# A second attention in transposed form: Q and K projected with features on partitions

**Trace summary.** One profiled execution on the slowest core, in us unless ns is written; L12 is line 12 of the kernel. 1 busy time (PEld: TensorE's weight loads), 2 busy tenths in 40 slices (PEclk: granted clock), 3 DMA queues, 4 the chain that ended last, 5 costly groups with the idle time before them and its releaser, 6 DMA issues.

```text
span 138.8 us, 2440 instructions; the slowest of 8 cores (135.5 to 138.8 us)
## 1 busy us (share of the span) xinstructions
PE 119.3 (86%) x869; PEld 81.0 (58%) x869; DVE 67.8 (49%) x157; ACT 56.5 (41%) x169; POOL 51.2 (37%) x61
## 2 busy tenths in 40 slices
PE   7999984998896999999699769799987799959970
PEld 2354642354553689999265447476755477649950
DVE  5012367436025322214916799999997542222231
ACT  3003442435119462225132344886675765522110
POOL 0000496099902660000319766876685000010001
PEclk9999999599999999999999999999999999999996
DMA  3999999999949850000000000000000000000001
GB/s 67 270 265 304 346 348 358 273 295 348 347 176 322 241 198 5 5 0 0 0 0 0 5 0 0 2 0 5 0 0 2 7 0 0 0 0 5 0 0 38
DMA packets 2316, 14.69 MB, mean 106 GB/s; under 512 B 256, under 2 KB 512, under 8 KB 1280
## 3 DMA queue, kind: packets, MB, share of 16 engines
q1 hardware_dynamic: 2160, 14.01, 32.1%
q10 hardware_dynamic: 144, 0.52, 1.4%
HBM read 14.40 MB, written 0.13 MB: 105 GB/s over the span
## 4 chain that ended last, share of the span: by engine, by line
PE 50%; DVE 22%; issue 16%; POOL 6%; ACT 3%; POOLq 0%; DVEq 0%; ACTq 0%
PE psum L446 8%; PE psum L303 6%; PE psum L351 5%; PE psum L368 4%; PE psum L541 4%; PE psum L458 3%; PE psum L432 3%; PE psum L333 3%; DVE roped L873 3%; PE psum L320 2%; DVE probs L894 2%; DVE minus_max L887 2%; POOL rms_inverse L987 2%; PE psum L528 2%; POOL ln_rstd L954 2%
## 5 line engine op out<-in xcount | busy, mean ns | idle before, releaser
L954 POOL TENSOR_TENSOR ln_rstd<-ln_var_eps,minus_half 128x1 f32<-128x1 f32 x6 | 3.3, 550 | 50.0 <-DVE ln_var_eps L796 50.0
L937 POOL TENSOR_TENSOR down_tree<-down_tree 128x512 f32<-128x512 f32 x12 | 14.9, 1265 | 0.2
L708 ACT ACTIVATE probs<-psum,minus_max 128x128 f32<-128x128 f32 x32 | 11.3, 369 | 8.0 <-DVE minus_max L887 4.7
L303 PE MATMUL psum<-zeros 128*128 128x512 bf16 x43 | 13.1, 460 | 1.0 <-DVE zeros L909 1.0
L976 POOL TENSOR_TENSOR rope_sin_part<-qkv_rows,sin_weighted 128x192 f32<-128x192 f32 x16 | 11.3, 728 | 3.8 <-ACT qkv_rows L682 3.8
L471 PE MATMUL psum<-w_qkv,x_t_layer 128*128 128x384 f32 x32 | 12.3, 506 | 0.3 <-ACT squares L688 0.2
L626 ACT ACTIVATE weights_t<-psum,minus_threshold 128x384 f32<-128x384 f32 (+1 forms) x16 | 8.0, 550 | 10.3 <-PE psum L351 10.3
L987 POOL TENSOR_TENSOR rms_inverse<-rms_inverse,minus_half 128x6 f32<-128x6 f32 x8 | 11.4, 1420 | 0.7
L774 DVE TENSOR_SCALAR weights_t<-psum 128x384 f32<-128x384 f32 (+1 forms) x16 | 7.6, 518 | 8.1 <-PE psum L351 8.1
L446 PE MATMUL psum<-x_t_hadamard,ug 128*128 128x192 f32 x64 | 11.4, 326 | 0.0
L446 PEld LDWEIGHTS psum<-x_t_hadamard,ug 128*128 128x128 f32 x64 | 10.7, 190 | 0.7 <-issue 0.4
(11 more groups left out here) (110 smaller groups left out, 229.0 us busy)
## 6 DMA issues: line engine op xcount, KB each, us to landing
w_qkv<-in_qkv SPq DMA_DIRECT2D x2, 1536.0 KB, 24.0
ug<-in_ug SPq DMA_DIRECT2D x2, 1024.0 KB, 15.6
w_out<-in_wout SPq DMA_DIRECT2D x1, 2048.0 KB, 31.6
ug<-in_ug SPq DMA_DIRECT2D x1, 2048.0 KB, 11.9
down_tree<-in_down SPq DMA_DIRECT2D x1, 1024.0 KB, 12.3
down<-in_down SPq DMA_DIRECT2D x1, 1024.0 KB, 33.5
tables<-in_tabs SPq DMA_DIRECT2D x1, 576.0 KB, 5.6
x_t_and_w_qk<-in_first ACTq DMA_DIRECT2D x1, 512.0 KB, 6.9
```

Source lines behind the costliest of these rows:

```text
L303: mm = nc.tensor.matmul(o, zeros[:], zeros[:].rearrange("p (a n) -> p a n", a=1).to_broadcast([P, 4, P]), start=True, stop=True)
L708: e = nc.scalar.activation(pr[:, k % 2, q, :], o[:, qb * P:(qb + 1) * P], ACT.Exp, bias=negm[:, k % 2, q:q + 1], accum_out=psum1[:, k % 2, ...
L937: nc.gpsimd.tensor_tensor(o[:, :, z, :, cols], a[:, :, 0, :, cols], a[:, :, 1, :, cols], ALU.subtract if z else ALU.add).then_inc(tree_don ...
```

**Old kernel.**

| | us |
|---|---|
| time, median of 3 runs | 140.58 (140.5 to 140.91) |
| the profiled execution's own time | 140.6 |
| its span, slowest core | 138.8 |
| TensorE busy over the span | 119.3 |
| VectorE / ScalarE / GpSimd busy | 67.8 / 56.5 / 51.2 |
| 66 to 120 us: TensorE / VectorE / ScalarE / GpSimd busy | 46.29 / 39.38 / 29.78 / 27.18 |

**Reference program.**

```python
x = layernorm(x + attn0(x)); x = layernorm(x + ffn0(x))
q, k, v = split(x @ w_qkv.T)               # 32, 8 and 8 heads of 64
q = q * rsqrt(mean(q * q) + 1e-6) * q_norm_w   # per token and head; k alike
q = q * cos + rot_half(q) * sin                # k alike; rot_half: (-x2, x1)
p = softmax(q @ k.T / 8 + mask)                # keys i-63 to i
x = layernorm(x + (p @ v) @ w_out.T)
x = layernorm(x + ffn1(x))
```

**Change tried.** A unit is now four query heads, one of each of four key/value heads, and there are eight units. Q and K are projected with features on partitions: the first halves of four heads' features (4 x 32) on 128 partitions in one block of columns, the second halves in another. Rotation then adds two column blocks, with no turn. Squares are summed over partitions by a matmul with a 128x4 table. K's inverse norms are spread over partitions by a matmul and multiplied in; Q's are the scale of the exponential, and the masked maximum is multiplied by them for its bias. Scores are matmuls of 32 rows by 64 columns, two for each score tile (first halves, second halves), into four banks of their own; VectorE adds the mask. GpSimd's share of the rotation goes to VectorE. V is projected for all heads in one matmul per token tile. Units 2 and 3, and 4 and 5, share one step of probabilities times V. The lists per engine are replaced by fixed orders, and the warming matmuls inside the stage are dropped; the table of constants is loaded earlier. The functions that these replace are the ones above.

```diff
+PV_GROUPS = ((0,), (1,), (2, 3), (4, 5), (6,), (7,))
...
+TENSOR_ORDER = (
+    ("q1", 0), ("k1", 0), ("q1", 1), ("k1", 1), ("sums_k", 0), ("q1", 2), ("sums_q", 0), ("sums_k", 1),
+    ("sums_q", 1), ("v1", 1), ("spread_k", 0), ("q1", 3), ("scores1", 0), ("q1", 4), ("sums_q", 2), ("scores1", 1),
+    ("spread_k", 1), ("sums_q", 3), ("scores1", 2), ("v1", 0), ("turn_p", 0), ("scores1", 3), ("sums_q", 4),
+    ("q1", 5), ("turn_p", 1), ("q1", 6), ("scores1", 4), ("sums_q", 5), ("q1", 7), ("sums_q", 6), ("pv1", 0),
+    ("scores1", 5), ("turn_p", 2), ("pv1", 1), ("out1", 0), ("turn_p", 3), ("scores1", 6), ("sums_q", 7),
+    ("out1", 1), ("pv1", 3), ("turn_p", 4), ("scores1", 7), ("out1", 2), ("turn_p", 5), ("out1", 3), ("pv1", 5),
+    ("turn_p", 6), ("pv1", 6), ("turn_p", 7), ("out1", 4), ("out1", 5), ("pv1", 7), ("out1", 6), ("out1", 7),)
+
...
+VECTOR_ORDER = (
+    ("rope_q", 0), ("rope_k", 0), ("rope_q", 1), ("eps_k", 0), ("rope_k", 1), ("eps_q", 0), ("rope_q", 2),
+    ("spread_k", 0), ("eps_k", 1), ("eps_q", 1), ("scale_k", 0), ("masks", 0), ("spread_k", 1), ("maxima", 0),
+    ("eps_q", 2), ("rope_q", 3), ("masks", 1), ("scale_k", 1), ("maxima", 1), ("probs", 0), ("eps_q", 3),
+    ("masks", 2), ("rope_q", 4), ("probs", 1), ("eps_q", 4), ("maxima", 2), ("masks", 3), ("rope_q", 5),
+    ("maxima", 3), ("eps_q", 5), ("rope_q", 6), ("masks", 4), ("eps_q", 6), ("probs", 2), ("probs", 3),
+    ("maxima", 4), ("masks", 5), ("rope_q", 7), ("maxima", 5), ("probs", 4), ("masks", 6), ("eps_q", 7),
+    ("maxima", 6), ("probs", 5), ("masks", 7), ("maxima", 7), ("probs", 6), ("probs", 7),)
+
+GPSIMD_ORDER = (
...
+            def q1(u):
+                if u == 0:
                     emptied(pe, ("xt", 2, 1, 0), ("xt", 2, 1, 1))
+                if u % 4 == 0:
+                    load_wait(pe, f"q1_{u // 4}")
+                o, done = claim(("q1", u), BANKS["q1"][u])
+                for z in range(2):
+                    for kb in range(KB):
+                        mm = nc.tensor.matmul(o[:, z * OWN:(z + 1) * OWN], w_q1[:, u, kb, z, :], x2[:, kb, HALO:NA],
+                                              start=kb == 0, stop=kb == KB - 1)
+                mm.then_inc(done, 1)
...
+            def k1(d):
+                if d == 0:
+                    load_wait(pe, "kv1")
+                    emptied(pe, ("xt", 2, 0, 0), ("xt", 2, 0, 1))
+                o, done = claim(("k1", d), BANKS["k1"][d])
+                for z in range(2):
+                    at = (2 * d + z) * P
+                    for kb in range(KB):
+                        mm = nc.tensor.matmul(o[:, z * NA:(z + 1) * NA], w_kv1[:, kb, at:at + P], x2[:, kb, :],
+                                              start=kb == 0, stop=kb == KB - 1)
+                mm.then_inc(done, 1)
...
+            def spread_k(d):
+                pe.wait_ge(rk_spread, d + 1)
+                o, done = claim(("spread_k", d), BANKS["spread_k"][d])
+                nc.tensor.matmul(o[:, HALO:NA], rk_wide[:, d, 0:4, :].rearrange("p r i -> p (r i)"), ident, start=True, stop=True)
+                nc.tensor.matmul(o[:, 0:HALO], rk_wide[0:HALO, d, 4:8, :].rearrange("p r i -> p (r i)"), ident[0:HALO, 0:HALO],
+                                 start=True, stop=True, skip_group_check=True).then_inc(done, 1)
...
+            def sums_q(u):
+                pe.wait_ge(q_summed, u + 1)
+                o, done = claim(("sums_q", u), BANKS["sums_q"][u])
+                nc.tensor.matmul(o[:, 0:4], square_sum[:, u % 2, :], row_group, start=True, stop=True).then_inc(done, 1)
...
+            def scores1(u):
+                if u == 0:
+                    scores_own_banks.append(u)
+                    for b in range(4):
+                        pe.wait_ge(emptied_[b], reads[b])
+                else:
+                    pe.wait_ge(scores_read, u)
+                if u % 4 == 0:
+                    emptied(pe, ("spread_k", u // 4))
+                pe.wait_ge(q_roped, u + 1)
+                for z in range(2):
+                    for qb in range(2):
+                        for r in range(4):
+                            g = slice(r * HALF, (r + 1) * HALF)
+                            mm = nc.tensor.matmul(ps[qb * WIN:(qb + 1) * WIN, r, 0:P], qt[g, u % 3, z, qb * WIN:(qb + 1) * WIN],
+                                                  kt[g, u // 4, z, qb * WIN:qb * WIN + P], start=z == 0, stop=z == 1)
+                mm.then_inc(scores_full, 1)
...
+            def pv1(u):
+                if (v := group_ending(u)) is None:
+                    return
+                first_u, n = PV_GROUPS[v][0], len(PV_GROUPS[v])
+                if v == 0:
+                    emptied(pe, ("v1", 0), ("v1", 1))
+                emptied(pe, ("turn_p", u))
+                o, done = claim(("pv1", v), BANKS["pv1"][v])
+                out_of = o[:, 0:2 * n * P].rearrange("p (b g w q) -> p b g w q", b=2, g=n, w=2)
+                at = first_u % 4
+                for qb in range(2):
+                    for r in range(4):
+                        mm = nc.tensor.matmul(out_of[HD1 * (r % 2):HD1 * (r % 2) + HD1, r // 2, :, qb, :],
+                                              v1r[:, qb, (4 * (u // 4) + r) * HD1:(4 * (u // 4) + r + 1) * HD1],
+                                              prt[:, at:at + n, r, qb * WIN:(qb + 1) * WIN], start=True, stop=True,
+                                              skip_group_check=True)
                 mm.then_inc(done, 1)
...
+            def squares_q(u):
+                if u >= 2:
+                    act.wait_ge(q_summed, u - 1)
+                o, _ = take(act, ("q1", u))
+                nc.scalar.activation(squares[:, u % 2, :, :].rearrange("p z t -> p (z t)"), o[:, 0:2 * OWN],
+                                     ACT.Square).then_inc(q_squared, 1)
...
+            def exps(u):
+                if u >= 2:
+                    filled(act, ("turn_p", u - 2))
+                act.wait_ge(mx_scaled, u + 1)
+                for r in range(4):
+                    e = nc.scalar.activation(pr[:, u % 2, r, :], sm[:, u % 2, r, :], ACT.Exp, bias=negr[:, u % 2, r:r + 1],
+                                             scale=rq[:, u % 3, r:r + 1], accum_out=psum1[:, u % 2, r:r + 1])
+                e.then_inc(exps_done, 1)
...
+            def rope(o, table, parts, roped, done, no, roped_done):
+                n = table.shape[-1]
+                nc.vector.tensor_tensor(parts.rearrange("p a z t -> p a (z t)"),
+                                        o.rearrange("p (a t) -> p a t", a=1).to_broadcast([P, 2, 2 * n]),
+                                        table.rearrange("p a z t -> p a (z t)"), ALU.mult).then_inc(done, 1)
+                nc.vector.wait_ge(done, no)
+                nc.vector.tensor_tensor(roped, parts[:, 0, :, :], parts[:, 1, ::-1, :], ALU.add).then_inc(roped_done, 1)
...
+            def rope_q(u):
+                if u == 0:
+                    dve.wait_ge(tabs_done, 1)
+                dve.wait_ge(q_squared, u + 1)
+                if u >= 3:
+                    dve.wait_ge(scores_full, u - 2)
+                bank, _, no = job["q1", u]
+                rope(ps[:, bank, 0:2 * OWN], rope_tab_q[:], parts_q[:, u % 2], qt[:, u % 3], emptied_[bank], no, q_roped)
...
+            def spread_k(d):
+                dve.wait_ge(rk_done, d + 1)
+                nc.vector.tensor_copy(rk_wide[:, d], rk[:, d, :].rearrange("p (r i) -> p r i", i=1).to_broadcast(
+                    [P, 8, HALF])).then_inc(rk_spread, 1)
...
+            def scale_k(d):
+                dve.wait_ge(k_roped, d + 1)
+                o, done = take(dve, ("spread_k", d))
+                nc.vector.tensor_tensor(kt[:, d], kr[:, d], o[:, 0:NA].rearrange("p (z t) -> p z t", z=1).to_broadcast([P, 2, NA]),
+                                        ALU.mult).then_inc(done, 1)
...
+            def eps_q(u):
+                if u >= 2:
+                    dve.wait_ge(rq_done, u - 1)
+                o, done = take(dve, ("sums_q", u))
+                nc.vector.tensor_scalar(ss_q[:, u % 2, :], o[:, 0:4], HD1 * RMS_EPS, None, ALU.add).then_inc(done, 1)
...
+            def masks(u):
+                dve.wait_ge(scores_full, u + 1)
+                if u >= 2:
+                    dve.wait_ge(exps_done, u - 1)
+                nc.vector.tensor_tensor(sm[:, u % 2], ps[:, 0:4, 0:P], near.rearrange("p (a j) -> p a j", a=1).to_broadcast(
+                    [P, 4, P]), ALU.add).then_inc(scores_read, 1)
...
+            def maxima(u):
+                dve.wait_ge(scores_read, u + 1)
+                nc.vector.tensor_reduce(negm[:, u % 2, :], sm[:, u % 2], AX.X, ALU.max, negate=True).then_inc(mx_done, 1)
+                dve.wait_ge(mx_done, u + 1)
+                dve.wait_ge(rq_done, u + 1)
+                nc.vector.tensor_tensor(negr[:, u % 2, :], negm[:, u % 2, :], rq[:, u % 3, :], ALU.mult).then_inc(mx_scaled, 1)
...
+            def square_sums_q(u):
+                pool.wait_ge(q_squared, u + 1)
```

(174 more changed lines are left out.)

305 lines of the change are left out of this document (78 added, 227 removed).

**Forecast.** TensorE was taken to bound the second attention: about 44 us of work, as before, plus 3 us idle makes 47 for 51, so 3.8 us less: 136.8 us, range 133.6 to 140.9.

**After the run.** Change in run time: -3.7%.

The new kernel takes 135.02 us (134.64 to 135.38) against 140.54 us for the old one on the same chip: ratio 0.9626, interval 0.9552 to 0.97. It is 5.5 us faster; I had forecast 3.8. The profiled execution took 135.38 us with a span of 133.6 us, before 140.6 and 138.8.

A forecast was written before the change was run, and what follows sets the result against it.

The forecast's parts named there:

- VectorE sets the pace, since it is busy 4.57 of 4.60 us: Old second attention: VectorE, busy 4.57 of 4.60 us between 93.40 and 98.00 us, sets the middle; TensorE the end.
- VectorE no longer limits the middle; TensorE works through 44 us with 3 us idle: New second attention: VectorE takes about 35 us for 39; TensorE's 44 us plus 3 idle make 47 for 51.
- The turns and mask matmuls: TensorE, second attention: the eight pairs of turns and the mask matmuls go, about 6 us less.
- the sums of squares: TensorE, second attention: the sums over partitions add some 2.5 us.
- VectorE's 3.7 us a unit: VectorE, second attention: 3.7 us a unit where a head took about 4.9, plus some 5.5 us once for K.
- Projections fill the start, so the gain is there: Start of the second attention: several units' projections fill TensorE while first norms are on their way; 3.8 us less in all.
- The scores, 1.1 us a unit: TensorE, second attention: score matmuls double, 16 passes take 0.60 us, so 32 about 1.1; 4 us more in all.
- The rival, TensorE stopped by the longer softmax chain in most units: Second attention: one set of score banks blocks the next unit, 0.7 us in each of eight, ending at 142.5 us; slower 0.16.

**Why the prediction was right in its direction and partly wrong in its reasons.**

**Faster, by 5.5 us.** The forecast of 136.8 us (133.6 to 140.9) against 140.58 held the measured 135.02 us. Several of the steps behind it fell all the same.

**The main cause.** The old kernel made a head of the attention every 4.4 us, the new one a unit of the same size every 3.0 us. From the first of eight to the last that is 21.1 us for 30.7, while the start grew by 2.8 us and the end by 1.1. The old pace was held by two things at once. One was a loop: VectorE's sum of squares, GpSimd's addition (0.48 us) and power (1.37 us), back to VectorE for the norm multiplication and the maximum, and then the next head's sum of squares. The other was work: in a pass of 4.60 us in the middle VectorE was busy 4.57 us and TensorE 4.43. Taking either away alone gained little. In the old kernel, about 0.9 us a head less on VectorE left the time at 140.7 us, 0.5 us a head less on TensorE at 141.4 us, and both at 139.8 us (ratio 0.9962), with the heads still 4.3 us apart. The power replaced by a multiplication of 0.20 us, with all other work kept, gave 138.4 us, all of it from the earlier first head, with the heads still 4.4 us apart. With both cuts and the short power together the heads came 3.84 us apart and it took 134.6 us, 0.9567 of the old time; 2.5 us of that gain is again the earlier first head. The change acts on both: VectorE drops the norm multiplication and no longer waits for GpSimd anywhere in the stage, and the turns and mask matmuls leave TensorE. That the old pace had these two causes is shown by the runs. That the new kernel is faster by lifting them is read from its trace: the cuts in the old kernel leave out other work than the change does, so that 134.6 and 135.0 us lie close proves nothing, and part of the shorter middle is work done ahead of it: before the first maximum VectorE worked 8.7 us for 6.4 and TensorE 13.9 for 10.1. How the work part divides between VectorE and TensorE once the loop is short was not run.

**"VectorE sets the pace, since it is busy 4.57 of 4.60 us."** This reading of the old kernel failed. VectorE filled its wait for GpSimd with the other heads' work; the loop and the work had nearly the same length, and the busy share showed only one of the two. With less work on VectorE its wait for GpSimd grew from 2.9 us, in three waits, to 6.3 us in all eight passes, and the time stayed.

**"VectorE no longer limits the middle; TensorE works through 44 us with 3 us idle."** As a sum this came close: TensorE was busy 42.3 us and idle 3.0 in a stage of 45.2, where the old kernel had 44.6 and 6.3 in 50.9. In part that is luck, as large terms were off both ways. The scores were forecast too high (below). The turns and mask matmuls that went had taken 8.6 us (groups of 3.2, 3.1 and 2.3), where the forecast had about 6. Against that, the sums of squares and the spreading of K's norms took 5.7 us (3.9 and 1.8), where it had 2.5 for the sums and nothing for the spreading. What failed outright is VectorE's part. It is busy 97% from 84 to 104 us in the new kernel too, and a second maximum, 5.4 us of work on VectorE, made it 3.6 us slower (138.6 us). A little of that is the clock: on the one core that kept the full clock the eight maxima took 24.3 us from first to last for 21.1. All score matmuls made twice, 4.1 us on TensorE, cost 1.8 us by the ratios, with an interval too wide to settle it, but from first to last maximum 23.4 to 23.5 us on all eight cores. So added work on either engine lengthens the new middle, by 3.2 and by 2.3 us or a little more, which is about two thirds of what was added there (an estimate, seven eighths of 5.4 and of 4.1 us); whether by the work itself or by the longer path to the exponential, on which both additions lie, was not run. VectorE's 3.7 us a unit was right: its eight operations per unit sum to 3.70 us by their means (0.69, 0.47, 0.69, 0.68, 0.16, 0.16, 0.17 and 0.69). The units come 3.0 us apart since the rotations of the first three are done ahead of the first scores, and neighbouring operations overlap a little.

**"Projections fill the start, so the gain is there."** The start gave nothing by itself; it lost 2.8 us. From the first projection to the first maximum the new kernel takes 14.2 us, the old one 11.4. TensorE does have four units of Q, all of K and half of V behind it by then, which shortens the middle. Of the loss, about 1.6 us is the clock, which the forecast left out: on six cores TensorE ran at the lower of its two levels in the first projections, and they take about 14.2 us here, the two others 12.5 and 12.6.

**The scores, 1.1 us a unit.** Mis-sized: twice as many passes took 0.71 us a unit, against 0.60 for the old ones. This alone made TensorE's sum about 3 us too high. The Trainium skill, "TensorEngine Tiling (Array Packing)", section "Tiling Modes", lists eight independent tiles of 32 rows by 64 columns and four of 64 by 64. The trace agrees: a pass cost 0.022 us against 0.0375.

**The exponential.** It was left out of the sum. An exponential of 128x128 takes 484 ns where it took 369, 32 of them 3.7 us more on ScalarE, which is full from 99 to 109 us and stands in the chain that ends last (1.88 us at 107.17 us). What of this reaches the time was not run. The source moved from PSUM to SBUF, and the scale is now read from memory for each partition. The Trainium skill, "ScalarE: Activation LUTs", section "What ACT_TABLE_LOAD costs", gives about 93 ns for each scale or bias that is read so. The trace's 115 ns is near that, but it does not part the two reasons.

**The rival, TensorE stopped by the longer softmax chain in most units.** It did not come. TensorE waited once for the mask to be added to the unit before, 0.5 us, and 3.3 us for everything in the stage.

**Norms as the scale of the exponential.** That the norm moves behind the scores was not needed to hide GpSimd: with the scores held back until the norms were there the new kernel took 0.9597 of the old time, as without (0.9626), each within 0.75%. Apart from some 0.6 us in the middle (21.6 to 21.7 us on seven cores for 21.0 to 21.1) the units' norms are ready by the new order alone. What the scale saves is, by the code, VectorE's multiplication; that was not run by itself.

**What to carry to other kernels.**

An engine that is 99% busy is not proved to be the limit: look in its fixed order for a wait that other work happens to fill, and follow the loop through the other engines back to the same step of the next round. Where a loop and an engine's work are equally long, cutting one leaves the pace as it is, and a cut of both at once shows a gain that neither has alone. To find that out, shorten each alone and then all together, and compare the distance between repeats as well as the whole time, as a start or an end that moves can hide it.

**What the runs showed of the hardware that I had not expected.**

- **GpSimd's power is slow and grows with columns.** On 128x6 elements it took 1.37 us, a multiplication of the same elements 0.20 us; on 128x4 it took 1.02 us, on 128x8 1.65 and on 128x1 0.55.
- **The clock fell at the start of the new stage.** On six of the eight cores the granted clock was 0.50, the lower of the two levels (1.2 GHz), for some microseconds between 68 and 74 us; in the old kernel it was 1.00 there on all. On the profiled core the first K projection took 2.57 us, and the second, the same program 3.7 us later, 1.47 us. The two cores whose clock stayed reached the first maximum 12.5 and 12.6 us after the first projection, the six others after about 14.2, so about 1.6 us of the gain was given back here. The cause is open. Ahead of the turns before the projections TensorE stood idle 1.25 us in the new kernel and 1.08 us in the old one, and then again about 0.3 us between them, but on the two cores whose clock stayed the idle times were the same 1.25 and 0.3 us.
- **Small score tiles overlap more.** 32 passes on tiles of 32x64 took little longer than 16 on tiles of 64x64 (0.71 and 0.60 us).
